# Deformable sampling: gathers released by halves of a block, at most two blocks ahead of the sampling

**Trace summary.** How to read it: one execution, slowest core, us unless ns; L and a number is a source line. 1 busy time by engine, 2 the same in 40 slices (tenths; PEclk the granted TensorE clock), 3 DMA queues, 4 the chain that set the end, 5 groups by cost and what they waited for, 6 DMA issues and landing times.

```text
span 6330.3 us, 68116 instructions
## 1 busy us (share of the span) xinstructions
PE 4306.7 (68%) x16380; PEld 2657.2 (42%) x16380; DVE 4528.7 (72%) x10677; ACT 997.4 (16%) x2075; POOL 4068.6 (64%) x4115
## 2 busy tenths in 40 slices
PE   4867676776677767766777676777676444459776
PEld 2444444444444445444444444444444333344332
DVE  6777778777787768776877787777677555556554
ACT  1211111111121112111111121112111111100000
POOL 0077777777777777777777777777777777730000
PEclk9988888888888888888888888888888777769999
DMA  7977777777787778777877787777676544458999
GB/s 269 315 241 252 255 259 241 255 253 252 239 267 248 250 231 285 248 245 241 267 261 252 235 267 250 257 253 235 222 230 217 164 154 154 155 180 336 421 421 413
DMA packets 931572, 1612.45 MB, mean 255 GB/s; under 512 B 80944, under 2 KB 605872, under 8 KB 929456
## 3 DMA queue, kind: packets, MB, share of 16 engines
q0 software_dynamic: 196608, 537.13, 25.8%
q1 hardware_dynamic: 138928, 537.74, 25.0%
q10 hardware_dynamic: 595968, 536.90, 24.9%
HBM read 1074.58 MB, written 536.87 MB: 255 GB/s over the span
## 4 chain that ended last, share of the span: by engine, by line
POOL 59%; issue 21%; ACTq 7%; PE 4%; DVE 4%; DMA 3%; POOLq 0%; ACT 0%; DVEq 0%; SPq 0%
POOL patch L856 59%; ACTq L1235 7%; DMA v<-vring 1%; DMA xs_mem<-x_dram 1%; DVE patch L583 1%; PE psA L957 1%; DVE bst L407 1%; DMA out_dram<-patch 1%; DVE vring L474 0%; PE psO L1104 0%; PE psT L1104 0%; PE psA L1104 0%; DVE patch L588 0%; DMA patch<-v,index_now 0%; PE psG L1017 0%
## 5 line engine op out<-in xcount | busy, mean ns | idle before, releaser
L856 POOL DMA_INDIRECT patch<-v,index_now x4096 | 4062.7, 992 | 1537.7 <-issue 1535.2
L957 PE MATMUL psA<-wB,xa_mem 128*128 128x364 f32 x3824 | 1683.1, 592 | 1046.1 <-DVE taps L486 1038.2
L583 DVE TENSOR_TENSOR patch<-patch,weight 128x512 f32<-128x512 f32 x2048 | 1291.3, 691 | 1000.9 <-DMA patch<-v,index_now 1000.5
L957 PEld LDWEIGHTS psA<-wB,xa_mem 128*128 128x128 f32 x3824 | 873.0, 242 | 1714.0 <-DVE taps L486 1215.9
L989 PE MATMUL psO<-sampT,wO_sb 128*128 128x512 f32 x2048 | 924.8, 594 | 7.2 <-ACT sampT L1140 6.5
L1003 PE MATMUL psT<-ident,xr_mem 128*128 128x128 f32 x2048 | 342.5, 322 | 635.2 <-DVE xr_mem L603 616.9
L1123 ACT ACTIVATE vring<-vring 128x512 f32<-128x512 f32 x512 | 320.3, 626 | 2579.4 <-DVE vring L474 2579.4
L588 DVE TENSOR_TENSOR patch<-patch 128x512 f32<-128x512 f32 x1024 | 661.9, 688 | 17.7
L1003 PEld LDWEIGHTS psT<-ident,xr_mem 128*128 128x128 f32 x2048 | 288.3, 169 | 802.2 <-DVE xr_mem L603 489.7
L474 DVE TENSOR_TENSOR vring<-psA,biasB 128x256 f32<-128x256 f32 x956 | 396.3, 415 | 188.1 <-PE psA L957 154.7
L989 PEld LDWEIGHTS psO<-sampT,wO_sb 128*128 128x128 f32 x2048 | 370.2, 191 | 378.1 <-issue 376.0
(11 more groups left out here) (209 smaller groups left out, 2597.8 us busy)
## 6 DMA issues: line engine op xcount, KB each, us to landing
v<-vring ACTq DMA_DIRECT2D x128, 2048.0 KB, 17.3
xa_mem<-x_dram SPq DMA_DIRECT2D x128, 1024.0 KB, 10.2
xr_mem<-x_dram SPq DMA_DIRECT2D x128, 1024.0 KB, 6.2
x<-xr_mem ACTq DMA_DIRECT2D x128, 1024.0 KB
xs_mem<-x_dram SPq DMA_DIRECT2D x112, 1024.0 KB, 6.3
patch<-v,index_now POOLq DMA_INDIRECT x4096
patch<-x SPq DMA_DIRECT2D x64, 1024.0 KB, 11.6
out_dram<-patch ACTq DMA_DIRECT2D x64, 1024.0 KB, 32.7
```

Source lines behind the costliest of these rows:

```text
L583: times = eng.tensor_tensor(part, part, w4, ALU.mult)
L856: eng.indirect_dma_start(out=patch[n][:, t, :], out_offset=None, in_=v2_flat[k], in_offset=bass.IndirectOffsetOnAxis(ap=index_now[n][:, t: ...
L957: mm = eng.matmul(conv_bank[wide][r][:, 0:NA], xa[m][j][:, c, r * W:(r + 1) * W], wB[:, c, :], start=(c == 0), stop=(c == CC - 1))
```

**Starting point.**

| what | value |
|---|---|
| median of 3 runs | 6322.67 us |
| span of the profiled execution | 6330.3 us |
| busy: PE / DVE / ACT / POOL | 4306.7 / 4528.7 / 997.4 / 4068.6 us |
| chain of waits that ended last: POOL / issue | 59% / 21% of the span |
| first and last gather start | 300.1 and 5609.8 us |
| gathers: count, idle of POOL before them, put down to issue | 4096, 1537.7 us, 1535.2 us |
| longest single idle before a gather | 289.8 us |
| DMA engines: mean rate over the span | 255 GB/s |

**Computes.**

```python
offsets = conv2d(x, offset_w, offset_b, 1)          # 3x3
mod = 1.0 + jnp.tanh(conv2d(x, mod_w, mod_b, 1))    # 3x3
kv = conv2d(x, kv_w, kv_b, 0)                       # 1x1
v = kv[:, C:].reshape(B, HEADS, HD, H, W)
...
def g(xq, yq, w):
    valid = (xq >= 0) & (xq <= W - 1) & (yq >= 0) & (yq <= H - 1)
    xc = jnp.clip(xq, 0, W - 1).astype(jnp.int32)
    yc = jnp.clip(yq, 0, H - 1).astype(jnp.int32)
    return img[:, yc, xc] * (w * valid)[None]
return g(x0, y0, w00) + g(x1, y0, w01) + g(x0, y1, w10) + g(x1, y1, w11)
...
sampled = _sample(v, grid) * mod[:, g_idx][:, :, None]
return conv2d(sampled.reshape(B, C, H, W), out_w, out_b, 0)
...
x = x + _L0_conv_ref(_gn(x), ...)   # group norm, then the layer above
x = x + _L1_conv_ref(_gn(x), ...)   # group norm, then ZCA whitening over all images
```

**Change tried.** In `gather`, the one wait at the head of a block, for the second half of block j of pair i - 2, goes. In its place stands one wait ahead of each half of 8 gathers: for the same half of block j of pair i - 1, that is, of the block two before. The buffers, their number and the order of the gathers stay as they are.

```diff
             def gather(b, k, i, m, j):
 
                 n = 2 * m + j
-                eng.wait_ge(sampled[j][1], b * PAIRS + i + 1)
                 eng.wait_ge(index_cp, (b * PAIRS + i) * 2 + j + 1)
                 alone(eng)
                 for t in range(NJ):
+                    if t % NH == 0:
+                        eng.wait_ge(sampled[j][t // NH], b * PAIRS + i + 2)
+                        alone(eng)
                     eng.indirect_dma_start(
```

**Forecast.** The prediction took GpSimd's gathers to bound the kernel, so added waits count in full: 6322.7 us before, plus 37.0 us for images 1 to 5 and 0.7 us for image 6, gives 6360 us, range 6338 to 6384.

**After the run.** Change in run time: +0.6%.

The changed kernel takes 6351.2 us, the median of 9 runs (6346.26 to 6363.76; one more, of 6341.14 us, is not among the nine, and with it the median would be 6350.8 us); the kernel before takes 6314.25 us, the median of 10 runs (6306.3 to 6324.01), the first three among them. The ratio is 1.006, with a 95% interval of 1.005 to 1.007: the change makes the kernel slower by 6351.2 - 6314.25 = 37 us. The profiled execution of after took 6355.84 us, its span is 6354.1 us.

What follows compares the result with a forecast made beforehand.

Steps and rivals of the forecast that it cites:

- GpSimd sets the pace, and a later release enters the end one to one: Through the sampling of the eight images 4096 gathers leave no gap; any wait added before one enters the end in full.
- Nothing is loosened, so nothing can be won: At every half the wait is for the block two before instead of four; a looser release could bring nothing.
- Inside an image the wait is already met, by some 19 us: At the first gather of image 3, the half it will wait for was sampled some 19 us earlier.
- VectorE is late after a boundary because it has prepared another image: After an image boundary VectorE, having prepared another image, samples late the half that the gather opening pair 1 needs.
- 7.4 us at the 33rd gather of images 1 to 5, 37.0 us in all: At the gather opening pair 1, image 3's wait of 7.4 us was taken for images 1 to 5: 37.0 us.
- The pairs behind are reached in time after that one wait: In the pairs after the opening of pair 1, no further wait once GpSimd is 7.4 us later.
- 0.7 us in image 6: At image 6's 33rd gather, with no statistics left to take: start 4330.1 us, half sampled 4330.8 us, 0.7 us of wait.
- Image 7 has none, as nothing is prepared ahead of it: At the boundary into image 7 no wait was counted, since nothing is prepared ahead of that image.
- The added waits are free when met: Before each half, a wait already met costs nothing, as those at block heads leave the same 0.30 us.
- The way to the other side, that gathers get shorter once GpSimd runs less far ahead: At all gathers, half of 45 ns might go: 92 us back, ending at 6268 us; faster by over 0.2%: chance 0.04.
- The time: For the whole kernel, 6360 us, from 6322.7 + 37.7 us; slower by over 0.2%: chance 0.85.

**Why the prediction was right.**

The main cause of the outcome, 6351.2 against 6314.25 us, is six waits of GpSimd, one at the opening of pair 1 in each of images 1 to 6, 40.6 us together in the trace of the changed kernel. GpSimd issues all gathers and has no time to spare, so they reach the end in full. With the wait for the block two before (the near wait) in the first four pairs of an image alone (four before in the others) the kernel took 6360.23 us against 6313.56 us before, with it in the other twelve alone 6316.23 us.

How late VectorE was at the other boundaries could be read from the trace of before. In image 1 the 33rd gather started at 1006.85 us, and the first half of pair 0 ended at 1012.03 + 0.69 = 1012.72 us, 5.9 us later:

```profile
1006.85 0.94 POOL L856 DMA_INDIRECT patch<-v,index_now  x1 [0.30 <-issue]
...
1012.03 0.69 DVE L594 TENSOR_TENSOR samp_mem<-patch 128x512 f32<-128x512 f32 x1
```

- *GpSimd sets the pace, and a later release enters the end one to one.* Right. Without the 0.30 us before every gather, 38.8 us of waits gave 37 us; with two blocks and one wait for a whole block, 66.6 us gave 68.5 us; with the near wait in the first four pairs alone, 44.5 us gave 46.7 us. The Trainium skill, GPSIMD Engine Reference, section "When to use GPSIMD", lists data-dependent gather and scatter among what only this engine does. In the trace all 4096 gathers are on POOL, 989 ns each with 0.30 us between them; that no other engine could issue them is not shown by any run here.
- *Nothing is loosened, so nothing can be won.* Right. With the waits by halves and the old distance the kernel took 6315.56 us, ratio 1.0005 (0.9996 to 1.0015).
- *Inside an image the wait is already met, by some 19 us.* Right: no wait there in the trace, and no measurable loss with the near wait in pairs 4 to 15 alone.
- *VectorE is late after a boundary because it has prepared another image.* Only a part of it. In the last pair of image 2 block 1 is sampled 19 us after block 0, with the preparation between them, but behind block 1 VectorE also waits 12.8 us for TensorE, as it ends each image with the residual and the Gram sum of the last block. These waits are 12.2 to 12.8 us at every boundary, 12.8 us at the one into image 7, where nothing is prepared. How the lateness divides between the two is open; no run took out either.
- *7.4 us at the 33rd gather of images 1 to 5, 37.0 us in all.* Right in place; that the sum is so near is in part luck. The waits are 8.25, 6.40, 8.49, 6.55 and 8.26 us, less 0.30 each, 36.5 us. Two errors cancel. The lateness of image 3 was taken for all five, and it is the largest: in the trace of before the half ends 5.9, 5.5, 7.4, 6.5 and 7.3 us after the start of the gather, 32.5 us in all. And the gather was taken to start when the half is sampled; in image 3 of after the half ended at 2348.09 us and the gather began at 2348.90 us, 0.81 us later, as in the other five (0.80 to 0.81 us). The lateness of all six boundaries of before, 33.4 us, and six such steps, 4.9 us, are 38.3 us, against the 38.8 us measured.
- *The pairs behind are reached in time after that one wait.* Right: in the changed kernel no other half ends less than 4.9 us before the gather that needs it.
- *0.7 us in image 6.* Too small: 2.64 - 0.30 = 2.3 us. Of the 1.6 us difference 0.8 is that same step from the end of the sampling to the start of the gather, and 0.2 that the gather stood at 4329.94 us and not at 4330.1 in the trace of before; for the rest, the half was later against GpSimd in this execution, for a reason that is not shown.
- *Image 7 has none, as nothing is prepared ahead of it.* Right that it has none: the half is ready 9.4 us before its gather. The reason is incomplete, as above; image 7 also has no values v left to compute.
- *The added waits are free when met.* Right: with the waits by halves for four blocks before, 0.30 us stand before the gathers as everywhere and the ratio is 1.0005.
- *The way to the other side, that gathers get shorter once GpSimd runs less far ahead.* Given little chance, and rightly: it is no mechanism of this change. The mean gather did fall from 992 to 989 ns, 9.8 us in all, but it is 989 and 990 ns in the two kernels that lose nothing and 991 and 990 ns in the two others, so it does not go with the distance; one profiled execution of before stands alone with 992.
- *The time.* The predicted 6360 us is 37.7 us above 6322.67 us, the median of three runs then at hand; over ten runs before is 6314.25 us. Nearly all of the 9 us between 6360 and 6351.2 us is this; the added time was forecast as 37.7 us and measured as 37 us.

**What to carry to other kernels.**

When one engine issues all the work and never waits, a release rule can only cost; its price is found by laying the new condition over the old timeline, gather by gather, at the places where the consumer is late, not in the steady stretch. How far a producer may run ahead must cover the longest delay of its consumer: here two blocks of about 20.3 us each (32 gathers took 40.7 us in the trace of before) cover the steady state with 19 us to spare, and miss the delay at five of the seven image boundaries by 6 to 8 us. Where the distance has to be short, releasing by halves gives back the time that the second half needs, here 31 us. And before the distance is made longer, look at what makes the consumer late: here 12.2 to 12.8 us at each boundary are waits for results of TensorE that the code asks for before it turns to data that may be there already. Whether moving them behind the first sampling of the next image would bring the 37 us back was not tried.

**What the runs showed of the hardware.**

A gather that had waited for VectorE began 0.80 to 0.81 us after the reported end of the operation it waited for, in all six cases of the changed kernel, and took 1.21 to 1.22 us, against a median of 946 ns. In the kernel with one wait for a whole block the gap is longer and the gather short: the second half at image 3 ended at 2363.59 + 0.69 = 2364.28 us, the gather began at 2365.28 us, 1.00 us later, and took 0.94 us; over its six cases the gap is 0.89 to 1.23 us. The Trainium skill, Perfetto Trace Analysis, section "Per-engine timelines", says that the propagation of a semaphore lies behind the reported end of a VectorE instruction; the trace agrees in that there is such a gap, but how the 0.8 us divide between this and GpSimd's own start is not shown by any run here.
